# Linear attention two chunks at a time, and spare products beside two preparations

**Profile.** The page is one execution under the profiler, slowest core; times in us unless marked ns, Lnnn a source line. Parts: engine busy times, 40 slices in busy tenths (PEclk is TensorE's granted clock), DMA queues, the critical chain, the costliest instruction groups (busy, mean ns, idle before and its releaser), DMA issues.

```text
span 1191.6 us, 24604 instructions
## 1 busy us (share of the span) xinstructions
PE 1001.0 (84%) x8488; PEld 584.0 (49%) x8488; DVE 822.7 (69%) x1933; ACT 589.0 (49%) x984; POOL 408.0 (34%) x594
## 2 busy tenths in 40 slices
PE   4865799988767999889988999889988999898892
PEld 1542234335532343357775343357775343287891
DVE  6335978775679797755778797753778786047774
ACT  1532056666320566755442566665452566745561
POOL 3430011225210114256542114255541354223771
PEclk8886899999767999999999999999998999989996
DMA  3503332143032000331250000331250010121422
GB/s 110 167 2 97 78 116 84 53 135 106 2 96 66 19 4 18 107 105 30 54 152 21 20 4 18 102 101 38 54 152 25 15 29 15 32 84 51 121 71 82
DMA packets 66142, 78.50 MB, mean 66 GB/s; under 512 B 12694, under 2 KB 47766, under 8 KB 65766
## 3 DMA queue, kind: packets, MB, share of 16 engines
q1 hardware_dynamic: 60134, 64.86, 18.9%
q0 software_dynamic: 5888, 12.07, 4.3%
HBM read 52.12 MB, written 27.92 MB: 67 GB/s over the span
## 4 chain that ended last, share of the span: by engine, by line
PE 55%; DVE 25%; ACT 6%; issue 5%; DVEq 4%; DMA 2%; POOL 1%; SPq 1%; POOLq 0%; ACTq 0%
PE PS L747 9%; PE PS L822 9%; PE PS L805 8%; DVE MXP L1453 8%; PE PS L866 6%; PE PS L875 3%; ACT WORK L1058 3%; PE PS L646 3%; PE PS L666 2%; PE PS L629 2%; PE PS L653 2%; PE PS L750 2%; PE PS L674 2%; PE PS L883 2%; DVE WORK L1716 1%
## 5 line engine op out<-in xcount | busy, mean ns | idle before, releaser
L1058 ACT ACTIVATE WORK<-PS 128x1024 f32<-128x1024 f32 (+3 forms) x384 | 292.2, 813 | 267.1 <-PE PS L805 265.8
L1453 DVE TENSOR_REDUCE MXP<-PS 128x1 f32<-128x512 f32 (+3 forms) x608 | 360.6, 656 | 41.5 <-PE PS L750 20.4
L1150 POOL TENSOR_SCALAR_AFFINE_SELECT WORK<-WORK 128x256 f32<-128x256 f32 (+1 forms) x384 | 189.2, 501 | 564.9 <-ACT WORK L1058 466.8
L747 PE MATMUL PS<-KS,QS 128*128 128x512 bf16 (+3 forms) x768 | 235.1, 347 | 38.8 <-DVE MXP L1453 27.3
L805 PE MATMUL PS<-QS,KS 128*128 128x512 bf16 (+3 forms) x768 | 178.3, 327 | 7.6 <-ACT WORK L1058 6.9
L822 PE MATMUL PS<-WORK,VS 128*9 128x512 f32 (+3 forms) x1536 | 159.9, 488 | 7.8 <-POOL WORK L1150 6.9
L747 PEld LDWEIGHTS PS<-KS,QS 128*128 128x128 bf16 x768 | 76.0, 99 | 181.6 <-DVE MXP L1453 125.5
L1190 POOL DMA_INDIRECT out_rows<-WORK,SCATTER x92 | 94.4, 1026 | 114.9 <-ACT WORK L1088 105.1
L805 PEld LDWEIGHTS PS<-QS,KS 128*128 128x128 bf16 x768 | 63.5, 98 | 91.4 <-ACT WORK L1058 47.7
L750 PE MATMUL PS<-CSTB 128*128 128x128 bf16 x512 | 104.9, 232 | 0.0
L1023 ACT COPY WORK<-PS 128x512 f32<-128x512 f32 x128 | 74.3, 589 | 47.2 <-PE PS L629 47.2
(11 more groups left out here) (218 smaller groups left out, 1385.3 us busy)
## 6 DMA issues: line engine op xcount, KB each, us to landing
q_parts<-PARTS SPq DMA_DIRECT2D x48, 128.0 KB, 2.3
QS<-q_parts SPq DMA_DIRECT2D x64, 96.0 KB
KS<-k_parts SPq DMA_DIRECT2D x64, 96.0 KB
QS<-q_parts SPq DMA_DIRECT2D x64, 64.0 KB
KS<-k_parts SPq DMA_DIRECT2D x64, 64.0 KB
k_parts<-PARTS SPq DMA_DIRECT2D x24, 128.0 KB, 2.3
KS<-out_rows SPq DMA_DIRECT2D x6, 512.0 KB, 6.2
XT<-in_x_cols SPq DMA_DIRECT2D x4, 512.0 KB, 3.7
```

The source lines that it names most:

```text
L747: last = nc.tensor.matmul(PS[:, bank, m * n:(m + 1) * n], QS[:, 2 * g + j // 2, tile(qt)], KS[:, 4 * g + j, k0:k0 + n], start=True, stop=n ...
L1058: nc.scalar.activation(probs[:, at % 2, 2 * pair:2 * pair + 2, 0:n], PS[:, 2 * pair:2 * pair + 2, 0:n], ACT.Exp, scale=SCALE).then_inc(exp ...
L1150: pool.affine_select(out=v, in_=v, compare_op=ALU.is_ge, fill=0.0, base=0, pattern=[[0, heads], [1, P]], channel_multiplier=-1).then_inc(d ...
L1453: nc.vector.tensor_reduce(MXP[:, slot, heads[0]:heads[0] + len(heads), qt], src, AX.X, ALU.max).then_inc(ring_read, 1)
```

**Old kernel.**

- profiled execution: 1193.36 us
- its span on the core: 1191.6 us
- TensorE busy: 1001.0 us (84%)
- VectorE busy: 822.7 us (69%)
- ScalarE busy: 589.0 us (49%)
- GpSimd busy: 408.0 us (34%)
- chain that ended last: TensorE 55%, VectorE 25%, ScalarE 6%

**Task.**

```python
x = L0_attn_x
x = _layernorm(x + linear_attention(x))   # phi = elu + 1, causal running sums of k v and of k
h = x + softmax_attention(_rmsnorm(x, g1))     # rotary, 16 heads of 8, causal
y = h + experts(_rmsnorm(h, g2))               # top 2 of 8, silu(x wg) * (x wu) @ wd
x = _layernorm(x + y)
```

**Change tried.** The loop of the linear stage takes chunks n and n + 1 in one turn: the scores of both, then the outputs of the two that lie four back. `WORK` is used with eight buffers instead of four, and the lag becomes four. Output turns come one chunk later, and the seventh follows the last outputs. In the two preparations without tiles TensorE runs four bfloat16 products of 512 columns at the end of each of the first 18 slots; they multiply constants into PSUM bank 4, and nobody reads them. `E_TILE` goes from 1 to 2, so the tiles beside the later preparations begin one slot later.

```diff
--- before.py
+++ after.py
@@ -75,7 +75,7 @@
 NS = len(STEPS)
 ATT = G * NS
 CHUNKS = G * NT
-LAG = 3
+LAG = 4
 SPLIT_AT = [(b, n) for b in (1, 2) for n in (16, 17, 18, 20, 21, 22, 24, 25)]
 
 
@@ -109,7 +109,7 @@
 
 
 E_TURN, E_OT, E_WO, E_AGG, E_RSA, E_RSB, E_NRM, E_NT, E_X1 = 0, 1, 2, 4, 4, 5, 6, 7, 14
-E_ROPE, E_V, E_TILE, E_MAX = 8, 12, 1, 18
+E_ROPE, E_V, E_TILE, E_MAX = 8, 12, 2, 18
 SLOTS = 34
 
 
@@ -644,7 +644,7 @@
                         pe.wait_ge(o_copied, b * 16)
                 for j in range(J):
                     last = nc.tensor.matmul(PS[32 * j:32 * j + HD + 1, 4 + u % 2, cols], VL[:, c, 4 * g + j, :],
-                                            WORK[:, n % 4, tile(j)], start=True, stop=(c == 0),
+                                            WORK[:, n % 8, tile(j)], start=True, stop=(c == 0),
                                             tile_position=(0, 32 * j))
                 if c:
                     if n == 1:
@@ -908,17 +908,28 @@
                     turn_hidden(b, s - 1)
                 max_pieces(b + 2, pieces[1:])
 
+            def spare(n):
+
+                if n < E_MAX:
+                    for _ in range(4):
+                        nc.tensor.matmul(PS[:, 4, :], eye_b, CSTB[:, 0:4, :].rearrange("p i n -> p (i n)"),
+                                         start=True, stop=True)
+
             def linear(b, soft):
-                for n in range(CHUNKS):
+                for n in range(0, CHUNKS, 2):
                     linear_scores(b, n)
+                    linear_scores(b, n + 1)
                     if n >= LAG:
                         linear_outputs(b, n - LAG, not soft)
-                    if n % 4 == 3 and n > 4:
-                        turn_outputs(b, n // 4 - 1)
+                        linear_outputs(b, n + 1 - LAG, not soft)
+                    if n % 4 == 0 and n > 4:
+                        turn_outputs(b, n // 4 - 2)
                     if soft:
                         soft_output(b - 1, n)
+                        soft_output(b - 1, n + 1)
                 for n in range(CHUNKS - LAG, CHUNKS):
                     linear_outputs(b, n, not soft)
+                turn_outputs(b, 6)
 
             def between(b):
 
@@ -931,6 +942,8 @@
                         if n == ROUTE_AT[step]:
                             soft_output(b, step)
                     prepare(b + 1, n, False)
+                    if not b:
+                        spare(n)
 
             def last_experts():
                 for n in range(TILES + 2):
@@ -1018,9 +1032,9 @@
             def linear(b, soft):
                 for n in range(CHUNKS):
                     act.wait_ge(ls_full, b * CHUNKS + n + 1)
-                    if n >= 4:
-                        act.wait_ge(lpv_done, b * CHUNKS + n - 3)
-                    nc.scalar.copy(WORK[:, n % 4, :], PS[:, n % 3, :]).then_inc(ls_copied, 1)
+                    if n >= 8:
+                        act.wait_ge(lpv_done, b * CHUNKS + n - 7)
+                    nc.scalar.copy(WORK[:, n % 8, :], PS[:, n % 3, :]).then_inc(ls_copied, 1)
                     if n % 4 == LAG - 1 and n > 4:
                         act.wait_ge(lpv_done, b * CHUNKS + n - LAG + 1)
                         copy_outputs(n // 4 - 1, 4 + (n // 4 - 1) % 2)
@@ -1153,7 +1167,7 @@
             def linear(b):
                 for n in range(CHUNKS):
                     wait_then(ls_copied, b * CHUNKS + n + 1)
-                    causal(WORK[:, n % 4, :].rearrange("p (j q) -> p j q", j=J), J, ls_masked)
+                    causal(WORK[:, n % 8, :].rearrange("p (j q) -> p j q", j=J), J, ls_masked)
                     if b and n in (8, 12):
                         add_bias(b, n == 12)
                 if not b:
@@ -1648,10 +1662,11 @@
                 for n in range(CHUNKS):
                     if (b, n) in SPLIT_AT:
                         split_weights(SPLIT_AT.index((b, n)))
-                    if n % 4 == 3 and n > 4:
-                        norm_outputs(b, n // 4 - 1, LIN_EPS)
+                    if n % 4 == 0 and n > 4:
+                        norm_outputs(b, n // 4 - 2, LIN_EPS)
                     if soft:
                         soft_output(b - 1, n)
+                norm_outputs(b, 6, LIN_EPS)
 
 
             def add_rows(b, choice, tiles):
```

**After the run.** Faster: a run takes 1.7% less time than it did.

The changed kernel takes 1175.84 us (median of 4 runs, 1174.23 to 1176.36), the kernel before 1195.65 us beside it: ratio 0.9833, 95% interval 0.9810 to 0.9856. The span of the profiled execution goes from 1191.6 to 1172.4 us. Of the page after: the span, the busy times, the granted clock of TensorE in 40 slices, and the chain that ended last.

The account below looks back on a forecast made before the run. The prediction took TensorE to bound the linear stage. From 1195.6 us it subtracted 9.5 us for the four linear stages and 4 us for the two preparations without tiles: about 1182 us, range 1173 to 1191.

Parts of the forecast that it names:

- The step that failed: Three later linear stages: TensorE already waits 3.5 us for VectorE's chain, gains ahead are mostly lost, 2 us saved each.
- The cost of changing between scores and outputs: Linear stage on TensorE: some 0.2 us per chunk; pairs pay it half as often, saving about 0.11 us a chunk.
- the first linear stage: Linear stage of batch 0: forecast to give 3.5 us.
- The longer lag: Linear stages: should spare most short waits for the output copy ahead of the turns; no separate size given.
- The turn behind the last outputs: End of each linear stage: last two turns follow each other with a VectorE normalization between, about 1.2 us more.
- The spare products: Two preparations without tiles: hold the clock, saving 3 to 4 us, take back perhaps 1.5; 2 us each, 4 together.
- The way to the slower side: Preparations without tiles: clock stays at half, spare products delay needed work, 20 us together, about 1206 us; slower chance 0.06.

**Why the prediction was right, and where it went wrong.**

The prediction was 1182 us, faster, with a range of 1173 to 1191 us; 1175.84 us was measured. Direction and range held, but the main cause was not in it: the gain of the three later linear stages was forecast as 6 us by a mechanism that is not the one that gave their 14.4 us.

**The main cause of the outcome** is the order of work on VectorE in the three later linear stages, not the pairs. There the chain of the softmax output (residual sum, mean square, norm) runs on VectorE while TensorE works through the chunks, and TensorE waits for it at chunk 18. Before, a normalization of a linear output stood directly ahead of the sum, of the mean square and of the norm's last step, and two of the three first waited for TensorE's turns, 0.68 and 1.68 us. The change moves turns and normalizations one chunk later, and so each normalization behind its step. With only this order changed in the kernel before, and nothing on TensorE, it took 1178.85 us (ratio 0.9855, 0.9806 to 0.9904), and the three stages fell from 132.5 to 118.3 us; the whole change brings them to 118.1 us. The changed kernel with the old order on VectorE was not run.

**The step that failed** was the one on these stages: that TensorE waits 3.5 us for VectorE's chain, so that what is gained ahead of the wait is mostly lost in it, and 2 us a stage are left. It took VectorE's chain as given and only asked what faster products on TensorE would do. The wait was read rightly, but not what stood inside the chain: 2.36 us of waiting for turns, and one normalization more than needed. From the first residual sum to the norm's last step the chain took 15.33 us before, 11.80 us with the order alone, 12.5 to 13.6 us in the changed kernel. The stages lost 3.6, 4.9 and 6.0 us, 14.4 us in sum where 6 were forecast. Half a clock was part of it: the 3.46 us of waiting were followed by transposes and products at half the clock (mean granted clock of the stage 0.96, with the other order 1.00), which made TensorE's busy time 39.0 us a stage instead of 37.6.

**The cost of changing between scores and outputs** was sized rightly for a chunk: 0.77 us after against 0.88 us, the 0.11 us foretold. That the first linear stage lost 3.56 us, where 3.5 were forecast, is in part luck. It took 31.07 us before and 29.58 us when the changed kernel takes its chunks one at a time again; in three other kernels with pairs it took 26.7 us. So the pairs are worth 2.9 us there, near the 3.1 us that 14 pairs with outputs beside them give at 0.22 us each, an estimate from the starts. The other 1.5 us came without pairs: 0.5 us since the seventh turn now lies behind the end of the stage, 0.5 us from a wait for GpSimd's mask near its start that is gone, the rest not followed. Together that is 4.4 us, and the profiled execution of the changed kernel gave 0.85 us of it back, as its stage began at a granted clock of 0.53, where the kernel before and these others began at 1.00. In the other three stages, taking the chunks one at a time cost only 2.4 us together, since VectorE's chain and a wait for GpSimd's mask fill the gap; that kernel took 1178.44 us. The 0.11 us appear between four narrow column tiles and the whole array, whatever the type: a group of four narrow float32 products follows another at 0.22 us, but the float32 turn follows it at 0.33 us. The Trainium skill, "TensorEngine Tiling (Array Packing)", Key Properties, says that a change of the tiling mode, not just of the tile, drains TensorE. The 0.11 us fit that, though no run changed the tiling alone.

**The longer lag** was also to spare most of the short waits for the output copy ahead of the turns. It spared one of three: they were 0.5 us in each of the three later stages before, and 0.7 us, none and 0.7 us after. What lag and buffers do can be read from two runs: the kernel before with the later turns and normalizations alone, and the changed kernel with its chunks one at a time, which has lag and buffers besides (and spare products and a later start of the tiles, which lie outside these stages). They took 124.5 and 120.5 us in the three stages. In the first of them 43.57 and 40.63 us, as the longest wait for GpSimd's mask was 3.0 and 0.9 us; in the last 39.74 and 39.90 us. So where TensorE does not wait for that mask, they make no difference that shows. A kernel with lag and buffers alone was not run.

**The turn behind the last outputs** was priced at 1.2 us a stage. In the first two batches the first transposes of the normalized rows came 3.04 and 2.97 us after the last outputs before, and 3.97 and 3.90 us after, 0.93 us more each; the price was near. Not foreseen was what else came with the later turns. The kernel before with turns and normalizations one chunk later took 1189.19 us (ratio 0.9941, 0.9916 to 0.9967), 10 us more than with VectorE's order alone. In the profiles 6.2 us of that lie in the three later linear stages (124.5 against 118.3 us), 4.2 of them in the first, with its wait of 3.0 us for GpSimd's mask, and 3.2 us in the two preparations without tiles (154.0 against 150.7 us). In the changed kernel the three stages are back at 118.1 us, with lag, buffers and pairs.

**The spare products** were counted with 4 us, 2 in each preparation. Without them the changed kernel took 1179.05 us (ratio 0.9871 against 0.9833), and its two preparations 3.0 and 0.5 us more, 3.5 us in sum. The sum was near, the shares were not. They hold the clock at 0.89 and 0.88, without them it is 0.76 and 0.71, but VectorE's score maxima alone take 30 and 29% of the chain that ended last in these stretches. Against the kernel before, the two stretches are only 0.6 us shorter, since the late turn is in them too: with neither the late turn nor the spare products, only VectorE's order changed, they took 150.7 us, with both 151.4 us. So in this kernel the spare products about paid for the late turn. The way to the slower side, a clock that stays at half with spare products in front of needed work, did not come.

**The later start of the experts' tiles** was not in the sum, and with the start put back the kernel took 1176.70 us (ratio 0.9843), inside the scatter.

**What to carry to other kernels.**

When an engine waits for another, read what the other one did in the time before the wait: a step that waits for a third party and that nobody needs soon may stand ahead of the step that is needed. Such a step is found in the timeline of the engine waited for, not in that of the one that waits. Here moving it behind, two calls exchanged on VectorE, took each of three stages from about 44.2 to 39.4 us. A cost per change that is measured rightly counts only in the stages where its engine is the limit; elsewhere it fills a wait.

**What the runs showed that was not expected.**

The gain came from a few lines that the change moved only to follow its later turns: the normalizations on VectorE. With the turns moved together with them in the kernel before, more than half of it was gone again, 1189.19 us instead of 1178.85 us with VectorE's order alone. And a wait of 3.46 us was dearer than it looked: taking 3.23 us of it away made the stage 4.7 us shorter; the other 1.45 us are TensorE's busy time, as the granted clock then stayed at full speed.

The same pattern is left on GpSimd. In the linear stage of batch 1 of the changed kernel it stood 2.26 us until the input rows had been transferred, to add a bias to them, with the masks that TensorE needed behind that, and TensorE waited 2.4 us. In the kernel before with the later turns it was a wait of 3.0 us. Whether putting the bias behind the masks would win this time was not run.
